# Edge sum times weight row: from VectorE, tile by tile, to GpSimd, by row group

## The edit

VectorE now only adds up the parts into `edge`. GpSimd then does the multiplication for the whole row group in one instruction of 128 x 512 elements, into a buffer of `xn2` that is free at that time, and adds the result to `x1` in a second one of the same size. `x1` waits for this addition. The multiplication of groups 2 and 3 also waits until the transposes of two groups before have read the `xn2` buffer. All RANKS and BUMPS are new, so the order of tasks on all engines is another. The wait of `row_max` is written so that it holds for any order of the `cmax` tasks.

```diff
@@ -174,69 +174,65 @@
 RANKS = {
-    "warm": (60.98, -105.65, 211.11, -129.23), "key_ones": (31.1, -91.37, 122.75, 317.48), "masks": (-88.61, 1, 1, 1),
...
+    "edge_mul": (340.62, 66.91, 60.34, -237.63), "edge_add": (344.19, -191.39, -21.02, 236.25),
+    "warm": (-230.65, 591.5, -24.89, 123.45), "key_ones": (366.98, 1186.02, 330.46, -360.42),
...
@@ -312,13 +308,14 @@
 
         add(("zero", g), "PE", (GW, 0.05), before("cols"), claim="E")
         add(("cols", g), "ACT", 0.62, [("col_sum", g, q) for q in range(g, NG)] + before("edge_w"), free=("zero", g))
-        add(("edge_sum", g), "DVE", 1.55, [("edge", og, j) for og, j in EDGES if og <= g and j // GT == g] + [("bias", g)],
-            rank=0, shared=4)
+        add(("edge_sum", g), "DVE", 0.25, [("edge", og, j) for og, j in EDGES if og <= g and j // GT == g], rank=0)
+        add(("edge_mul", g), "POOL", 1.5, [("edge_sum", g)] + ([("norm", g - 2)] if g > 1 else []), shared=True)
+        add(("edge_add", g), "POOL", 1.5, [("edge_mul", g), ("bias", g)], shared=True)
         add(("nbr", g), "ACT", 0.62, [("acc", g, BLOCKS - 1)] + before("group"), free=("acc", g, 0))
         add(("base", g), "PE", (4 * GW, 0.05), [("xnT", g), ("gnn_w",)] + before("base"), claim="M0")
         add(("edge_w", g), "PE", (4 * GW, 0.05), [("cols", g), ("base", g)])
         add(("group", g), "PE", (4 * GW, 0.05), [("nbr", g), ("base", g)])
-        add(("x1", g), "DVE", 2.04, [("group", g), ("edge_sum", g), ("edge_w", g)], free=("base", g))
+        add(("x1", g), "DVE", 2.04, [("group", g), ("edge_add", g), ("edge_w", g)], free=("base", g))
         add(("rstd", NG + g), "ACT", 0.56, [("x1", g), ("rstd", NG + g - 1)])
         add(("refine", NG + g), "DVE", 0.78, [("rstd", NG + g)], shared=3)
         add(("xn2", g), "DVE", 0.64, [("refine", NG + g)] + ([("norm", g - 2)] if g > 1 else []), shared=True)
@@ -366,7 +363,7 @@
             add(("chunk", i), "PE", (cols + QK * more, 0.02 + 0.03 * more), after, claim="ANY")
             add(("cmax", i), "DVE", 0.17 + 0.00104 * cols, [("chunk", i)], free=("chunk", i))
         for hp in range(2):
-            add(("row_max", g, hp), "DVE", 0.18, [("cmax", mine[len(mine) // 2 * (hp + 1) - 1])])
+            add(("row_max", g, hp), "DVE", 0.18, [("cmax", i) for i in mine if CHUNKS[i][1] // 2 == hp])
             add(("turn_max", g, hp), "PE", (GW, 0.05), [("row_max", g, hp)], claim="ANY")
             add(("max_rows", g, hp), "DVE", 0.72, [("turn_max", g, hp)], free=("turn_max", g, hp))
     for i, (g, k, hp) in enumerate(UNITS):
@@ -857,6 +854,20 @@
                     pool.wait_ge(gnn_w_in, 16)
                     pool.tensor_tensor(rows, rows, w["gnn_bias"].unsqueeze(1).to_broadcast([P, GT, H]), ALU.add
                                        ).then_inc(s["bias"], 1)
+                elif kind == "edge_mul":
+                    g = name[1]
+                    pool.wait_ge(s["edge_sum"], nth("edge_sum", g))
+                    pool.wait_ge(gnn_w_in, 16)
+                    if g > 1:
+                        pool.wait_ge(s["norm"], nth("norm", g - 2))
+                    pool.tensor_tensor(xn2[:, g % 2, :, :], w["gnn_w3"].unsqueeze(1).to_broadcast([P, GT, H]),
+                                       edge[:, g, :].unsqueeze(2).to_broadcast([P, GT, H]), ALU.mult).then_inc(s["edge_mul"], 1)
+                elif kind == "edge_add":
+                    g = name[1]
+                    rows = x1[:, tiles(g), :]
+                    pool.wait_ge(s["edge_mul"], nth("edge_mul", g))
+                    pool.wait_ge(s["bias"], nth("bias", g))
+                    pool.tensor_tensor(rows, rows, xn2[:, g % 2, :, :], ALU.add).then_inc(s["edge_add"], 1)
                 else:
                     if kind == "add_quad":
                         t, other = 4 * name[1], 4 * name[1] + 2
@@ -925,17 +936,11 @@
                     g = name[1]
                     last = max(nth("edge", *e) for e in EDGES if e[0] <= g and e[1] // GT == g)
                     dve.wait_ge(s["edge"], last)
-                    link(dve.reduce_sum(edge[:, g, :], edge_parts[:, tiles(g), 0:g + 1], AX))
-                    dve.wait_ge(s["bias"], nth("bias", g))
-                    for j in range(GT):
-                        i = GT * g + j
-                        last = dve.scalar_tensor_tensor(out=x1[:, i, :], in0=w["gnn_w3"], scalar=edge[:, g, j:j + 1],
-                                                        in1=x1[:, i, :], op0=ALU.mult, op1=ALU.add)
-                    last.then_inc(s["edge_sum"], 1)
+                    dve.reduce_sum(edge[:, g, :], edge_parts[:, tiles(g), 0:g + 1], AX).then_inc(s["edge_sum"], 1)
                 elif kind == "x1":
                     g = name[1]
                     rows = x1[:, tiles(g), :]
-                    dve.wait_ge(s["edge_sum"], nth("edge_sum", g))
+                    dve.wait_ge(s["edge_add"], nth("edge_add", g))
                     dve.wait_ge(s["group"], nth("group", g))
                     dve.wait_ge(s["edge_w"], nth("edge_w", g))
                     link(dve.tensor_tensor(rows, bank_of("base", g)[:].rearrange("p (i d) -> p i d", d=H), rows, ALU.add))
@@ -971,8 +976,7 @@
                                    ).then_inc(s["cmax"], 1)
                 elif kind == "row_max":
                     g, hp = name[1:]
-                    last = max(i for i, x in enumerate(CHUNKS) if x[0] == g and x[1] // 2 == hp)
-                    dve.wait_ge(s["cmax"], nth("cmax", last))
+                    dve.wait_ge(s["cmax"], max(nth("cmax", i) for i, x in enumerate(CHUNKS) if x[0] == g and x[1] // 2 == hp))
                     some = slice(4 * hp, 4 * hp + 4)
                     dve.tensor_reduce(neg_max[:, g, some], chunk_max[:, g, some, 0:g + 1], AX, ALU.max, negate=True
                                       ).then_inc(s["row_max"], 1)
```

More of the change, by code:

```diff
@@ L183 @@
-    "edge_sum": (-135.42, -208.64, 28.85, 82.13), "nbr": (-341.58, 288.03, -862.25, 341),
-    "base": (-298.42, 332.72, -196.18, 141.86), "edge_w": (98.11, 9.87, 188.42, 560.01),
[4 rows of a table removed]
[L189 to L204, removed]
@@ L205 @@
-    "mix_turn": (116.16, -203.78, 230.98, -486.11), "gate_shift": (-212.37, 92.68, -216.52, 58.71),
-    "gate_exp": (-26.91, 49.08, -288.56, -315.83), "shared": (-125.98, 218.87, -39.84, 712.47),
[3 rows of a table removed]
-    "fxT": (139.98, -119.25, 6.59, 160.35), "nonzero": (169.28, -275.43, -284.99, -115.24),
[4 rows of a table removed]
-    "out_exp": (-167.35, 416.48, -71.46, -184.24), "result": (153.21, 15.62, -39.92, 210.52),
-    "store": (-625.76, -169.96, 40.56, -114.93), "turn_over": (5812.44, 224.34, -54.33, 231.85),
-    "resid": (-90.59, 124.74, -40.01, 516.05), "fc_m": (-82.19, -1997.03, -144.36, 167.77),
@@ new lines @@
+    "warm": (-230.65, 591.5, -24.89, 123.45), "key_ones": (366.98, 1186.02, 330.46, -360.42),
+    "masks": (-112.83, 1, 1, 1), "stats1": (346.47, -53.01, 69.88, 166.45), "rstd": (-535.91, 223.27, 230.99, 69.02),
+    "refine": (116.92, -192.85, 353.14, -485), "xn": (605.69, 37.19, 311.32, -61.32),
+    "xn_b": (85.52, -166.9, 117.33, -181.22), "bias": (219.93, 226.97, 332.2, -683.45),
+    "turn": (33.04, -81.78, -53.18, -8.69), "xnT": (-278.08, 311.51, -93.29, 103.57),
+    "zero": (4262.05, 271.07, 144.26, 102.99), "cols": (4.52, 140.83, 4708.4, 49.32),
@@ new lines @@
+    "edge_sum": (318.75, 152.65, -90.05, -326.47), "nbr": (388.59, -26.41, 267.99, 744.08),
+    "base": (-38.94, -213.25, 4799.71, -358.18), "edge_w": (332.47, -18.24, -133.01, 438.36),
[4 rows of a table added]
+    "features": (156.5, -425.23, -303.15, -54.36), "sxT": (-41.73, 547.36, -34.56, 130.37),
+    "keys": (59.73, 25.2, 212.85, -102.88), "queries": (-168.92, 496.1, 262.84, -249.79),
+    "hi_k": (231.15, -345.99, 293.33, 43.9), "lo_k": (287.42, -185.46, 232.76, 427.69),
+    "hi_q": (-78.89, 269.45, 54.86, -19.45), "lo_q": (451.58, 331.4, -992.3, 331.15),
@@ new lines @@
+    "values": (2.24, -153.89, 937.55, 397.89), "v": (318.4, 428.38, -738.8, 157.44),
+    "own": (-36.88, 186.89, 38.16, 164.33), "own_back": (-84.69, -154.36, 128.55, 219.79),
+    "acc": (73.61, 4688.77, 763.49, 701.67), "edge": (229.49, -172.5, 27.83, 203.74),
+    "col_sum": (-145.01, 0.74, 264.88, -181.54), "chunk": (-284.45, -615.05, -416.92, 151.86),
+    "cmax": (359.85, 5300.84, 533.52, 105.22), "row_max": (4514.62, 332.28, -657.71, 92.31),
+    "turn_max": (147.58, 134.84, -697.17, -166.59), "max_rows": (19.08, -49.73, 89.52, 710.5),
@@ new lines @@
+    "scores": (-139.61, 115.38, -64.36, -166.71), "exp": (-1.52, -44.73, 14.33, 42.57),
+    "pv": (359.91, 121.61, 65.27, 121.94), "add_pair": (57.79, 79.56, 39.98, -29.39),
+    "add_quad": (-136.6, 451.65, 198, 32.56), "pair_v": (-494.18, -52.25, -241.1, 160.81),
+    "quad_v": (286.45, 322.72, -9.28, 577.91), "sums": (239.59, 55.67, -149.08, 241.36),
+    "row_sums": (180.7, -149.16, 379.78, 72.33), "early": (44.42, 147.28, 151.58, 148.07),
```

(21 more changed lines are left out.)

## What the kernel has to compute

```python
def _L0_gnn_ref(node_features, edge_features, adj, weight, bias):
    neighbor_node_features = adj @ node_features
    neighbor_edge_features = jnp.einsum('ij,ji->i', adj, edge_features)[:, None]
    support = jnp.concatenate((node_features, neighbor_node_features, neighbor_edge_features), axis=1)
    return support @ weight + bias
...
x = x + _L0_gnn_ref(_layernorm(x, axis=-1), adj, adj, L0_gnn_weight, L0_gnn_bias)
x = x + _L0_ffn_ref(_layernorm(x, axis=-1)[None], ...)[0]
return x
```

## Baseline

| what | value |
|---|---|
| time, median of 3 runs | 224.5 us (224.45 to 225.31) |
| the profiled execution's own time | 220.37 us |
| span of its slowest core (core 2) | 218.6 us; the other cores 214.7 to 218.0 |
| TensorE busy, fillers included | 202.1 us, 92% |
| VectorE busy | 153.4 us, 70% |
| ScalarE busy | 111.9 us, 51% |
| GpSimd busy | 41.2 us, 19% |
| read from HBM | 28.19 MB; the 16 DMA engines 0.90 busy over 0 to 30 us, 0.96 over 30 to 48, 0.99 over 48 to 76, 0.83 over 76 to 100, then nearly idle |

### One profiled run, no edit

The page is one execution under the profiler, slowest core; times in us unless marked ns, Lnnn a source line. Parts: engine busy times, 40 slices in busy tenths (PEclk is TensorE's granted clock), DMA queues, the critical chain, the costliest instruction groups (busy, mean ns, idle before and its releaser), DMA issues.

```text
span 218.6 us, 4057 instructions; the slowest of 8 cores (214.7 to 218.6 us)
## 1 busy us (share of the span) xinstructions
PE 202.1 (92%) x1357; PEld 119.9 (55%) x1357; DVE 153.4 (70%) x441; ACT 111.9 (51%) x235; POOL 41.2 (19%) x41
## 2 busy tenths in 40 slices
PE   6599999948999999999999999999999999999970
PEld 2254344624546556576564785768467776676540
DVE  2638963835678871479888888898658877996734
ACT  8932022132881235983258845799365768442111
POOL 3014320010000000030000307560487830000000
PEclk9999999999999999999999999999599999999998
DMA  5899999999999993993000000000000000000000
GB/s 178 244 294 333 338 346 237 241 341 343 334 296 233 321 336 87 278 306 96 3 0 1 0 9 12 4 0 0 3 0 3 1 3 0 1 4 15 0 0 12
DMA packets 12292, 28.72 MB, mean 131 GB/s; under 512 B 1392, under 2 KB 3824, under 8 KB 12272
## 3 DMA queue, kind: packets, MB, share of 16 engines
q1 hardware_dynamic: 12272, 28.46, 42.5%
HBM read 28.19 MB, written 0.26 MB: 130 GB/s over the span
## 4 chain that ended last, share of the span: by engine, by line
PE 66%; SPq 13%; DMA 8%; DVE 6%; issue 3%; ACT 3%; DVEq 0%; ACTq 0%
PE bank_A L1318 18%; SPq L813 8%; DMA blocks<-adj_turned 8%; PE bank_O L1431 5%; PE bank_A L1397 3%; PE bank_S L1418 3%; PE bank_A L1418 3%; PE bank_S L1397 3%; SPq L805 3%; PE bank_O L1447 3%; PE bank_E L1418 2%; PE bank_E L1332 2%; DVE probs L782 2%; PE bank_S L1369 2%; PE bank_S L1364 1%
## 5 line engine op out<-in xcount | busy, mean ns | idle before, releaser
L1318 PE MATMUL bank_A<-blocks,xn 128*128 128x512 f32 x128 | 60.6, 597 | 2.5 <-DVE xn L899 2.2
L1318 PEld LDWEIGHTS bank_A<-blocks,xn 128*128 128x128 f32 x128 | 22.8, 190 | 23.7 <-issue 21.2
L782 POOL TENSOR_TENSOR probs<-probs 128x768 f32<-128x768 f32 (+3 forms) x12 | 18.5, 1551 | 86.1 <-PE bank_O L1431 85.5
L970 DVE TENSOR_REDUCE chunk_max<-bank_A 128x1 f32<-128x512 f32 (+1 forms) x31 | 19.9, 650 | 4.9 <-PE bank_A L1397 4.7
L970 DVE TENSOR_REDUCE chunk_max<-bank_S 128x1 f32<-128x512 f32 (+1 forms) x32 | 19.0, 602 | 5.3 <-PE bank_S L1397 5.0
L921 DVE CUSTOM_DVE_ANT_0 strips<-strips,blocks 128x512 f32<-128x512 f32 (+3 forms) x24 | 15.5, 652 | 6.0 <-DMA strips<-adj_rows 5.9
L1201 ACT ACTIVATE keys<-bank_S 32x512 fp32r<-32x512 f32 x32 | 18.8, 588 | 0.8 <-PE bank_S L1369 0.2
L921 DVE CUSTOM_DVE_ANT_0 probs<-probs,blocks 128x512 f32<-128x512 f32 (+3 forms) x16 | 10.0, 639 | 12.7 <-DMA probs<-adj_rows 12.7
L957 DVE TENSOR_TENSOR keys<-bank_S,keys 32x512 fp32r<-32x512 f32 x16 | 11.0, 686 | 8.6 <-ACT keys L1201 8.3
L782 POOL TENSOR_TENSOR blocks<-blocks 128x1024 f32<-128x1024 f32 x6 | 14.2, 2377 | 11.2 <-PE bank_O L1431 10.5
L1397 PE MATMUL bank_S<-keys,queries 96*128 96x512 f32 (+1 forms) x32 | 14.8, 462 | 0.0
(11 more groups left out here) (286 smaller groups left out, 395.7 us busy)
## 6 DMA issues: line engine op xcount, KB each, us to landing
blocks<-adj_turned SPq DMA_DIRECT2D x32, 512.0 KB, 13.9
strips<-adj_rows SPq DMA_DIRECT2D x15, 256.0 KB, 13.9
probs<-adj_rows SPq DMA_DIRECT2D x13, 256.0 KB, 15.3
x<-x_tokens SPq DMA_DIRECT2D x4, 256.0 KB, 8.5
pack<-weights SPq DMA_DIRECT2D x1, 837.5 KB, 17.2
strips<-adj_rows SPq DMA_DIRECT2D x3, 192.0 KB, 9.1
strips<-adj_rows SPq DMA_DIRECT2D x3, 128.0 KB, 8.7
pack<-weights SPq DMA_DIRECT2D x1, 320.0 KB, 10.2
```

The costliest lines, as they stand in the source:

```text
L782: last = engine.tensor_tensor(total, total, prob_view(other, strip, many), ALU.add)
L970: dve.reduce_max(chunk_max[:, g, 2 * h + half, c:c + 1], bank_of("chunk", i)[:, 0:cols], AX).then_inc(s["cmax"], 1)
L1318: last = pe.matmul(bank[:], xn[:, first + j, :], blocks[:, n % BLOCK_RING, j, :], start=i == 0 and j == 0, stop=i == BLOCKS - 1 and j == B ...
```

## On the chip

The kernel now needs 1.6% more time.

The changed kernel is slower. Over 20 runs of each, it takes 226.16 us (224.08 to 229.69) against 222.5 us (220.33 to 225.31) for the kernel before: a ratio of 1.0163, 95% interval 1.0127 to 1.0198. Some executions of either kernel are longer at a lower granted clock; medians and ranges are over all runs, the ratios are formed to leave such runs out, and so a ratio can differ by up to 0.4% from the quotient of the two medians beside it. The profiled execution's slowest core (core 2, as before) has a span of 222.3 us against 218.6 us, and the mean granted clock of the eight cores is 0.966 to 0.981, where it was 0.977 to 0.993.

The account below looks back on a forecast made before the run. TensorE was taken to bound the kernel, after the stream of blocks up to about 48 us. The change proper at 0, perhaps 0.5 us won, and a new order of unknown sign gave 224.0 us, range 221.2 to 227.0 us.

Parts of the forecast that it names:

- the change proper: VectorE's products moved to GpSimd: neither what is removed nor what is added sets the end, so the sum is 0.
- the new order of tasks: All engines, at hand-overs and in the last 20 us: can win or lose a microsecond or two, sign unknown.
- What the change moves: VectorE loses 1.14 us per group, GpSimd gains about 3.3; before the last group's x1, 3.3 of 14.5 us room used.
- Its worth: The move to GpSimd: perhaps 0.5 us won where VectorE's shorter queue hands something to TensorE sooner.
- The room on TensorE: From 100 to 126 us: TensorE busy 26.00 of 26 us, not stopping for VectorE, which is busy 23.16 us.
- The rival named for the slower side: TensorE waits for exponentials or alternates matmul kinds after 126 us, GpSimd's 13 us hold up VectorE: 226.5 us; slower 0.25.

## Review

### Why the prediction was wrong

The prediction put the change proper at 0 and the new order of tasks at a microsecond or two either way, which made 224.0 us against 224.5, a ratio of 0.998. The measured ratio is 1.016. That 226.16 us still lies inside the stated range of 221.2 to 227.0 us is luck: in the 20 runs the kernel before took 222.5 us and not 224.5. The main cause of the loss is the new order of tasks on VectorE, not the move to GpSimd.

**What the change moves does lie off the path (right).** The prediction took 1.14 us of VectorE's products per group off, put about 3.3 us on GpSimd, and found 14.5 us of room before x1 of the last group. GpSimd's pair took 2.3 us (1.04 and 1.27), in group 0 of the changed kernel up to 2.75 us; its busy time grew by 10.0 us (41.2 to 51.2), not 13. x1 never waited for it. With the term moved to GpSimd and every engine's old order kept, the kernel took 0.983 of the time of the kernel before (0.970 to 0.995, four runs).

**Its worth was undersized.** The prediction gave the move 0 to 0.5 us. By that run it was 1.0 to 6.6 us of 220.6, middle 3.8; the medians alone say 3.0.

**The step that failed: the new order "can win or lose a microsecond or two".** Against the old order with the term on GpSimd (0.983), the new one (1.016) costs 3.4% (1.0163 / 0.9827), some 7 us; by the medians alone it is 3.0%. With the new order and the term back on VectorE the kernel was still slower than the kernel before, 1.0085; why it is slower yet, 1.016, with the term on GpSimd in that order is open. Within the new order, two single placements on VectorE make up the loss against the kernel before:

- The four small instructions that write the mask `late_kept` stand where GpSimd adds probabilities. One of them takes 2,294 ns instead of 190, TensorE stops 1.28 us on all eight cores, and from 160 to 180 us all eight show a clock of 0.83 to 0.91 where all were at 1.00. With only this task moved back to about 140 us, the ratio fell from 1.016 to 1.006. Put at 159 to 165 us in the kernel before, where GpSimd adds, and with nothing else changed, it made that kernel 3.8% slower (four runs, 225.2 to 229.8 us), of which the stop alone is 1.2% and the rest goes with a lower clock.
- x1 of row group 2, the task that adds TensorE's result to the sum and on whose statistics TensorE then waits, stands behind the product of a strip that lands near 99 us. VectorE waits for the strip up to 2.8 us in the profiled execution, and TensorE stops up to 2.0 us. With only x1 put ahead of that product, the ratio fell to 1.004.

With both moved it was 0.996 (0.993 to 0.999). So these two make up the whole loss against the kernel before, but not all that the new order costs: 0.996 is still 1.3% above the 0.983 of the old order with the term on GpSimd (0.7% by the medians), and the cause of that rest is open.

The room on TensorE was misread in a way that can be named. The prediction noted that from 100 to 126 us VectorE was busy 23.16 of 26 us and that TensorE, busy 26.00 of 26, did not stop for it, and took from this that lateness on VectorE would be worth little. How late VectorE may be can be read from the five cores of the changed kernel on which TensorE stopped for x1: VectorE waited 2.79, 2.42, 1.99, 1.59 and 1.45 us for the strip, and TensorE stopped 2.0, 1.6, 1.2, 0.8 and 0.6 us, each time about 0.8 us less. The mask's instruction that came 2.1 us late stopped TensorE 1.28 us, again 0.8 less. So there were 0.8 us of room at both places, and what went beyond it stopped TensorE in full.

**The rival named for the slower side was close by luck.** It said 226.5 us, 0.9% above 224.5, by TensorE waiting for exponentials or alternating between kinds of matmuls after 126 us, and by GpSimd's new 13 us holding up VectorE. The time is near the measured 226.2 us and the ratio of 1.016 is not. TensorE did wait in the new order, but for x1's statistics near 100 us and for a chunk maximum near 170 us. GpSimd did hold up VectorE, but not with the new 10 us: it was the additions that were always there, which the old order had kept clear of the one instruction they block. The prediction gave slower 0.25, below both other outcomes.

**The trap of VectorE and GpSimd side by side.** In these traces an instruction that writes `late_kept` waited for the end of a GpSimd addition, whereas chunk maxima, which read PSUM, ran at 0.68 to 0.69 us beside the same additions. The Trainium skill, "SBUF — State Buffer", section "Who interferes with whom", says that `tensor_scalar` can use both port pairs, of which one is shared with GpSimd and held for a whole instruction, and that `tensor_reduce` never contends on trn2. The traces agree: 2,294 ns against 190 for the first, no change for the second.

### What to carry to other kernels

When a change comes with a new schedule, the two are separate changes: pin the old order, put the new work into the gaps, and time that first. Here it was worth 1.7% (four runs, interval 0.5 to 3.0%), and the new schedule hid it. In a fixed order, look for two things before trusting it: a consumer whose inputs are there but which stands behind a task that waits for a late transfer, and a small SBUF-to-SBUF `tensor_scalar` on VectorE placed while GpSimd works. Here a TensorE that was 100% busy stood next to a VectorE that was 89% busy, and the room between them was 0.8 us: what counts is how long VectorE may be late, not TensorE's share.

### What the runs showed of the hardware that was not expected

- Four `tensor_scalar` instructions of 64 x 64 values take 0.80 us or, with a GpSimd addition of 128 x 1024 values under way, 2.6 to 2.9 us on every core of the four kernels in which they stand so. The wait is not shared out: one instruction takes all of it (1,995 to 2,311 ns) and the others their usual 190 ns.
- GpSimd multiplies 128 x 512 values, both inputs broadcast, in 1.04 us and adds 128 x 512 values from two full tiles in 1.27 us, though on three cores of the changed kernel the first of the four took 1.7 us.
- A stop of TensorE does not always bring the clock down. With `late_kept` written at 159 to 165 us in the kernel before, TensorE stopped 2.5 us on five cores and 2.3 us on three: of the five, cores 1, 3 and 6 kept 1.00 from 160 to 180 us, and cores 0 and 5 fell to 0.66, with 13.7 us at half clock in a row although TensorE was busy throughout from 164 to 176 us. The Trainium skill, "TensorE: Matmul & The Clock Gate", Part 1, has the clock set by how busy the engine has recently been. The traces agree in that the clock of the five cores where it fell did so within the stop or behind it, but the stop alone does not decide it: it ended at 163.23 us on core 0 and at 163.44 us on core 1, and only core 0's clock fell. No run shows what made the difference.
- A single stretch of 3.4 us at half clock costs some 1.5 us in this kernel: from x1 of group 3 to the end, cores of the kernel before take 87.9 us without one and 89.5 us with one, and cores of the changed kernel 90.7, 92.2 and 93.8 us with one, two and three.
